# A transformer layer on one core: the attention scores of two heads issued together

## What was changed

The scores are issued only at even steps, for two steps at once: those of head 0 and of head 1 of a pair, for the same batch element. For each of the two 128-query tiles six matmuls alternate between the two heads, that is between partitions 0 to 47 and 64 to 111 and between the two score banks. The order of steps becomes head within batch element (b = s // 2 % 2, a = s % 2), and the consumers follow that order. The wait of the scores on the maxima now asks for both of the preceding steps.

```diff
+        def heads_before(s):
+            n = s - C_LAG - 3
+            return [2 * (n // 4) + n % 4] if n >= 0 and n % 4 < 2 else []
...
-                act.wait_ge(av_done, i * STEPS + 2 * hd + 2)
+                act.wait_ge(av_done, i * STEPS + 4 * p + a + 3)
...
-                    if s >= C_LAG + 2 and (s - C_LAG) % 2 == 0:
-                        ctx_high(i, (s - C_LAG - 2) // 2)
+                    for hd in heads_before(s):
+                        ctx_high(i, hd)
...
-                b = s % BPB
+                b = s // 2 % BPB
...
             def scores(i, s):
-                p, a, b = s // 4, s // 2 % 2, s % 2
+                p, b = s // 4, s // 2 % 2
...
-                    pe.wait_ge(max_done, i * (STEPS * QT) + (s - 1) * QT)
+                    pe.wait_ge(max_done, i * (STEPS * QT) + s * QT)
...
-                rows = slice(64 * a, 64 * a + DH)
+                lower, upper = slice(0, DH), slice(64, 64 + DH)
+                ks = slice(b * N, (b + 1) * N)
                 for q in range(QT):
                     qs = slice(b * N + q * P, b * N + (q + 1) * P)
-                    ks = slice(b * N, (b + 1) * N)
-                    last = three(psum[:, SCORE_BANK[s % 2], q * N:(q + 1) * N],
-                                 qh[p % 2][rows, qs], ql[p % 2][rows, qs], kh[p % 2][rows, ks], kl[p % 2][rows, ks])
-                last.then_inc(sc_done, 1)
+                    out0 = psum[:, SCORE_BANK[0], q * N:(q + 1) * N]
+                    out1 = psum[:, SCORE_BANK[1], q * N:(q + 1) * N]
+                    qhi, qlo, khi, klo = qh[p % 2], ql[p % 2], kh[p % 2], kl[p % 2]
+                    pe.matmul(out0, qhi[lower, qs], khi[lower, ks], start=True, stop=False)
+                    pe.matmul(out1, qhi[upper, qs], khi[upper, ks], start=True, stop=False)
+                    pe.matmul(out0, qhi[lower, qs], klo[lower, ks], start=False, stop=False)
+                    pe.matmul(out1, qhi[upper, qs], klo[upper, ks], start=False, stop=False)
+                    last0 = pe.matmul(out0, qlo[lower, qs], khi[lower, ks], start=False, stop=True)
+                    last1 = pe.matmul(out1, qlo[upper, qs], khi[upper, ks], start=False, stop=True)
+                last0.then_inc(sc_done, 1)
+                last1.then_inc(sc_done, 1)
...
             def context(i, s):
-                hd, b = s // 2, s % 2
+                hd, b = 2 * (s // 4) + s % 2, s // 2 % 2
...
                 for s in range(STEPS + C_LAG):
-                    if s < STEPS:
+                    if s < STEPS and s % 2 == 0:
                         scores(i, s)
```

More of the change, by code:

```diff
@@ L863, in work @@
                             qk_low(i + 1, 0, which)
-                    if s >= C_LAG + 2 and (s - C_LAG) % 2 == 0:
-                        ctx_low(i, (s - C_LAG - 2) // 2)
+                    for hd in heads_before(s):
+                        ctx_low(i, hd)
                     if 1 <= s <= STEPS:
```

## The computation

```python
q = split_heads(x @ wq + bq); k = split_heads(x @ wk + bk); v = split_heads(x @ wv + bv)
scores = einsum('bhqd,bhkd->bhqk', q, k) * scaling + attn_bias[:, None, :, :]
ctx = einsum('bhij,bhjd->bhid', softmax(scores), v).transpose(0, 2, 1, 3).reshape(b, n, d)
x = _rmsnorm(x + ctx @ wo + bo, alpha1, gamma1)
x = _rmsnorm(x + silu(x @ w1 + b1) @ w2 + b2, alpha2, gamma2)
out = _layernorm(x_in + x)
```

## Baseline

| What | Value |
|---|---|
| Median of three runs | 1943.31 us (1943.23 to 1946.19) |
| Profiled execution, span from first to last instruction | 1931.5 us |
| PE (TensorE matmuls) busy | 1892.1 us, 98% of the span |
| VectorE (DVE) busy | 1113.6 us, 58% |
| ScalarE (ACT) busy | 1110.5 us, 57% |
| GpSimd (POOL) busy | 773.8 us, 40% |
| Chain that ended last | PE 92%, ACT 3%, issue 2%, DVE 2%, POOL 1%, DMA 1% |
| Score matmuls | 1536, three lines of 512 |
| Granted TensorE clock, mean | 0.996 of full speed |

### One profiled run, no edit

How to read it: one execution, slowest core, us unless ns; L and a number is a source line. 1 busy time by engine, 2 the same in 40 slices (tenths; PEclk the granted TensorE clock), 3 DMA queues, 4 the chain that set the end, 5 groups by cost and what they waited for, 6 DMA issues and landing times.

```text
span 1931.5 us, 34773 instructions
## 1 busy us (share of the span) xinstructions
PE 1892.1 (98%) x10816; PEld 1643.1 (85%) x10816; DVE 1113.6 (58%) x2758; ACT 1110.5 (57%) x2623; POOL 773.8 (40%) x1286
## 2 busy tenths in 40 slices
PE   8999999999999999999999999999999999999997
PEld 6788988889888898888989888898898988889876
DVE  5737557374663746647475473755737456374653
ACT  5647556474664746546565565755647456474654
POOL 4716335063450625416254251533506335062341
PEclk9999999999999999999999999999999999999999
DMA  5401102020010200102001020010201002010010
GB/s 142 126 1 38 40 9 69 2 64 14 13 65 2 77 1 17 61 2 77 1 17 61 10 69 1 26 52 10 69 1 49 29 10 69 1 61 1 17 42 17
DMA packets 51409, 69.41 MB, mean 36 GB/s; under 512 B 7696, under 2 KB 44304, under 8 KB 51216
## 3 DMA queue, kind: packets, MB, share of 16 engines
q1 hardware_dynamic: 51216, 67.01, 10.8%
HBM read 54.41 MB, written 12.58 MB: 35 GB/s over the span
## 4 chain that ended last, share of the span: by engine, by line
PE 92%; ACT 3%; issue 2%; DVE 2%; POOL 1%; DMA 1%; SPq 0%; ACTq 0%; POOLq 0%; DVEq 0%
PE psum L932 30%; PE psum L934 27%; PE psum L933 27%; PE psum L993 6%; ACT prob L614 1%; PE psum L1040 1%; DVE ctx_l L742 1%; ACT kh L596 1%; DVE pt_l L740 1%; DMA xt_raw<-in_x_t_dram 0%; DVE prob L776 0%; ACT w_h L586 0%; ACT pt_h L621 0%; DMA stage_x<-in_L_gnn_w_dram 0%; ACT ctx_h L629 0%
## 5 line engine op out<-in xcount | busy, mean ns | idle before, releaser
L476 POOL TENSOR_SCALAR prob<-prob,rrec 128x256 f32<-128x256 f32 x512 | 278.8, 556 | 276.7 <-DVE rrec L783 276.7
L491 POOL TENSOR_SCALAR ms<-ss 128x1 f32<-128x1 f32 x128 | 31.6, 247 | 792.0 <-ACT psum L661 706.5
L813 DVE SCALAR_TENSOR_TENSOR sil<-tnh,sil 128x512 f32<-128x512 f32 x192 | 137.9, 718 | 316.7 <-ACT sil L650 316.7
L614 ACT ACTIVATE prob<-prob,nmax 128x256 f32<-128x256 f32 x512 | 255.0, 501 | 67.6 <-DVE nmax L776 66.8
L776 DVE CUSTOM_DVE_ANT_0 prob<-psum,nadj 128x256 f32<-128x256 f32 x512 | 196.4, 421 | 151.3 <-PE psum L934 147.8
L934 PE MATMUL psum<-w_h,g_l 128*128 128x384 f32 x768 | 258.5, 337 | 0.0
L933 PE MATMUL psum<-w_l,g_h 128*128 128x384 f32 x768 | 257.6, 335 | 0.0
L932 PE MATMUL psum<-w_h,g_h 128*128 128x384 f32 x768 | 257.5, 335 | 0.0
L649 ACT ACTIVATE tnh<-psum,hb 128x512 f32<-128x512 f32 x192 | 131.9, 687 | 217.1 <-PE psum L934 217.1
L932 PE MATMUL psum<-x1t_h,w_h 128*128 128x512 f32 x576 | 228.7, 397 | 1.2 <-issue 1.2
L933 PE MATMUL psum<-x1t_l,w_h 128*128 128x512 f32 x576 | 229.0, 398 | 0.0
(11 more groups left out here) (118 smaller groups left out, 4641.7 us busy)
## 6 DMA issues: line engine op xcount, KB each, us to landing
xt_raw<-in_x_t_dram SPq DMA_DIRECT2D x48, 256.0 KB, 4.1
x<-in_x_dram SPq DMA_DIRECT2D x64, 192.0 KB, 2.6
out_dram<-x SPq DMA_DIRECT2D x64, 192.0 KB, 1.9
xg<-in_x_dram SPq DMA_DIRECT2D x62, 192.0 KB, 3.4
nadj<-in_adj_dram SPq DMA_DIRECT2D x16, 512.0 KB, 3.9
stage_x<-in_L_gnn_w_dram SPq DMA_DIRECT2D x12, 384.0 KB, 3.3
stage<-in_L_gnn_wq_dram SPq DMA_DIRECT2D x1, 576.0 KB, 4.0
stage<-in_L_gnn_wk_dram SPq DMA_DIRECT2D x1, 576.0 KB, 6.4
```

Of the source, the lines that this page charges most:

```text
L476: last = pool.tensor_scalar(prob[:, s % SLOTS, q * N:(q + 1) * N], prob[:, s % SLOTS, q * N:(q + 1) * N], rrec[:, c:c + 1], 0.0, ALU.mult, ...
L614: act.activation(part, part, ACT.Exp, bias=nmax[:, c:c + 1], scale=-1.0, accum_out=rsum[:, c:c + 1]).then_inc(exp_done, 1)
L813: dve.scalar_tensor_tensor(out=sil[:, f % 2, :], in0=tnh[:, f % 2, :], scalar=1.0, in1=sil[:, f % 2, :], op0=ALU.add, op1=ALU.mult).then_i ...
```

## Measured

The edit saved 4.5% of the run time.

The changed kernel took 1854.74 us (median of 4 runs, 1852.34 to 1855.27) against 1943.67 us (4 runs, 1943.23 to 1946.19) for the kernel before: a ratio of 0.9549, 95% interval 0.9525 to 0.9573, or 89 us less. The forecast was 1869 us.

The account below looks back on a forecast made before the run. The prediction took TensorE to bound the kernel: 1943 us, minus 44 for fewer entries into scores, minus 60 for overlap, plus 30 for waits, gives 1869 us. Range: 1825 to 1920 us in 8 cases of 10.

Parts of the forecast that it names:

- TensorE set the pace: In a block's attention TensorE is busy for 63.95 of 64 us, so time saved there counts if other engines keep up.
- entering and leaving the scores less often: Score groups per block: 8 entries instead of 15, 0.39 us each with exit, 44 us saved over the run.
- the overlap would save about 60 us: A pair's 12 score matmuls: both row halves streaming at once saves up to 91 us; 60 us counted as an estimate.
- about 30 us would be given back in waits: Scores wait for both preceding steps' maxima and get both heads' scores late, with VectorE almost without slack: about 30 us lost.
- steps that shrink by a sixth: Block's attention: shorter steps leave VectorE, busy 6.93 of 8 us in the dense part, almost no slack; within the 30 us.
- The strongest way to a slower kernel: No overlap, and maxima waits stop TensorE 0.5 us at each of 128 pairs: 64 us against 44, near 1963 us; slower 0.09.

## Looking back

### Why the prediction was right, and which term was mis-sized

The main cause: score matmuls of the two heads run at the same time on the two halves of the array's rows. In the changed kernel they start in twos, nearly always within 0.01 us, so a pair's twelve matmuls take six slots of 0.117 us instead of twelve; over 128 pairs that is 90 us of TensorE's time. It is shown by two kernels that entered the scores equally often and ran the same matmuls. In both, the transposes cut the group of scores in two at six of the eight pairs of a block. With the cut between the two query tiles, so that the heads still alternate, the kernel took 0.9742 of the kernel before's time (1889.2 us); with the cut between the two heads, so that nothing overlaps at these six pairs, 0.9949 (1926.2 us). The two were on different chips, each beside the kernel before, so the ratios are what counts. With three quarters of the overlap gone, hardly any gain was left. The Trainium skill, TensorEngine Tiling (Array Packing), section Key Properties, states that different tiles can execute in parallel; these traces agree, with a factor of two for two halves.

- That TensorE set the pace, so that time saved on it would count: right. It was on 92% of the chain that ended last, and 79 of the 127 us that the trace shows as saved on it (90 + 37) came through.
- That entering and leaving the scores less often would save 44 us: right in kind, slightly too large. It was worked out from the entry and exit beside a projection, 0.39 us. Most groups of scores follow a context and are followed by transposes, which is cheaper; the traces leave 37 us for the 112 entries saved, 0.33 us each (0.34 by the distances between starts at such a group). When 96 entries were put back with the overlap kept, the span grew by 35.5 us, 0.37 us each.
- That the overlap would save about 60 us, as a middle between nothing and 91: this is the term that was mis-sized. It measured 90 us of slots, the whole of it. The prediction had the bound right and then split the difference for want of a row that showed overlap.
- That about 30 us would be given back in waits on the maxima and on an almost full VectorE: right in kind, too small. The waits of TensorE on other engines grew from 18 to 66 us, by 47. The prediction laid this to steps that shrink by a sixth and leave VectorE no slack. No row of it shows the sixth: from the first group of scores of a block to the last, a step went from 2.96 to 2.63 us, a ninth. VectorE is indeed busy for 7.94 of 8 us in the densest window, but it had 7.64 of 8 in one window of the kernel before, in which TensorE was busy throughout. They are not only waits of the scores on the maxima (17.7 us of idle time) but also of the transposes on GpSimd's probabilities (16.8) and of the contexts on their low parts (9.3).
- The errors mostly cancel, and that is luck: -44 - 60 + 30 = -74 was forecast, and -37 - 90 + 47 is in the trace, which makes -79 in the span before rounding. The overlap was 30 us too small, the waits were 17 too small and the entries 7 too large. The medians lie 89 us apart, since the profiled execution of before was some 10 us faster than its timed runs, at a mean granted clock of 0.996.
- The strongest way to a slower kernel, no overlap and 0.5 us of waiting for the maxima at each pair, did not come about: the overlap was complete, and the idle time of scores before the maxima was 17.7 us over 128 pairs, 0.14 us each.

What sets the 47 us exactly stays open. With half of GpSimd's multiplication and half of VectorE's low part left out, the changed kernel fell by 18 us, but the kernel before fell by 12 with the same reductions, so only some 4 to 9 us (by ratios, medians or spans) belong to the shorter steps. With VectorE taking both maxima of a pair at once the waits on the maxima vanished and others grew by more, and the kernel took 1879.3 us. The waits move between the maxima, the probabilities and the low parts rather than disappear. Neither the new order of steps nor the tighter wait on the maxima was tried by itself, and whether the two heads' scores need separate PSUM banks to overlap was not tried either.

### What to carry to other kernels

If two matmuls each use at most half of the array's rows, put their operands in different halves and their outputs in different banks, and issue them alternately: here two then cost the slot of one. Do not count on the whole of it: of 127 us taken off TensorE's own work, 47 came back as waits on the engines behind, and lighter work for two of these engines won back only some 4 to 9 us more than it did in the kernel before. To prove an overlap, keep the number of switches of work the same and change only which matmuls stand together; merely changing the order within one group left half of the overlap in place.

### What the runs showed of the hardware that was not expected

Matmuls on different halves of the rows need not start in the order in which they were issued. With all six of head 0 issued ahead of the six of head 1, the twelve took 1.05 us from the first start to the last, nine slots: head 1's first matmul started within 0.01 us of head 0's third, three matmuls ahead of its turn. (The two heads share their lines there; which is which is read from the distances between starts.) On one half alone twelve matmuls in a row took twelve slots, 1.41 us. These are the first and the last of two steps side by side in the kernel before:

```profile
507.64 0.38 PE L932 MATMUL psum<-kh,qh 48*128 48x256 f32 x1
...
509.04 0.28 PE L934 MATMUL psum<-kh,ql 48*128 48x256 f32 x1
```

The Trainium skill, TensorE: Matmul & The Clock Gate, section The mechanism, says that matmuls start and end strictly in program order and that only weight loads are pulled ahead; the trace with the heads in turn differs in the starts of matmuls.

Entering a group of half-row matmuls from full-row ones costs time twice, and so does leaving it: the first start is about 0.09 us late, and the second start comes 0.22 us after the first instead of 0.12. On the way out to transposes the first start is again 0.09 us late and the second 0.06 (to a projection, 0.09 and 0.10). The entry cost the same with and without the overlap. The Trainium skill, TensorEngine Tiling (Array Packing), section Key Properties, says that a change of tiling mode drains the engine. The traces agree in that each change of mode costs time, 0.33 to 0.37 us for an entry and its exit together; no row shows the drain itself.
